# Cross-attention keys split and transferred in three thirds, the first two ahead of the last scores that read the buffer

### What is the reference?

```python
H = 16
def mha(q, k, v):                      # per batch: q 100 x 128, k and v 1444 x 128
    qh = q.reshape(B, Nq, H, d); kh = k.reshape(B, k.shape[1], H, d); vh = v.reshape(B, v.shape[1], H, d)
    scores = jnp.einsum('bqhd,bkhd->bhqk', qh, kh) / jnp.sqrt(jnp.asarray(d, q.dtype))
    attn = jax.nn.softmax(scores, axis=-1)
    out = jnp.einsum('bhqk,bkhd->bqhd', attn, vh)
    return out.reshape(B, Nq, C)
...
kv = context @ kv_w + kv_b
```

### Which lines change?

GpSimd splits the keys block by block: all four operations on one third before the next third. The key transfers go out by thirds as well, six for each third, and those of the first two thirds wait only for the scores of batch b-1 up to eight units before its last. Units 16 to 23 read chunks 8 to 11, which is the last third. The number of packing transfers for a batch grows by 2 * TERMS = 12.

```diff
-            NPACK = (MROWS + 2 * TERMS) * 16
+            NPACK = (MROWS + 4 * TERMS) * 16
...
-                                sp.wait_ge(score_ps, at(b * NU))
-                                for j in range(TERMS):
-                                    sp.wait_ge(kparts_ready, at(p * NKPART + (3, 9, 12)[K_PART[j]]))
-                                    sp.sem_inc(passed, 1)
-                                    sp.dma_start(kx[rp][term_rows(j), :, :], kp[K_PART[j]][:, :]).then_inc(packed_in, 16)
+                                for t in range(3):
+
+                                    sp.wait_ge(score_ps, at(b * NU - 8 if t < 2 else b * NU))
+                                    for j in range(TERMS):
+                                        k = slice(t * TBLK, (t + 1) * TBLK)
+                                        sp.wait_ge(kparts_ready, at(p * NKPART + 4 * t + (1, 3, 4)[K_PART[j]]))
+                                        sp.sem_inc(passed, 1)
+                                        sp.dma_start(kx[rp][term_rows(j), :, k], kp[K_PART[j]][:, k]).then_inc(packed_in, 16)
...
                                     klink(pool.tensor_copy(kp[0][:, k], krest[:, k]))
-                                for k in ks:
                                     klink(pool.tensor_tensor(krest[:, k], krest[:, k], kp[0][:, k], ALU.subtract))
                                     klink(pool.tensor_copy(kp[1][:, k], krest[:, k]))
-                                for k in ks:
                                     klink(pool.tensor_tensor(kp[2][:, k], krest[:, k], kp[1][:, k], ALU.subtract))
```

### What did one profiled run look like?

The page is one execution under the profiler, slowest core; times in us unless marked ns, Lnnn a source line. Parts: engine busy times, 40 slices in busy tenths (PEclk is TensorE's granted clock), DMA queues, the critical chain, the costliest instruction groups (busy, mean ns, idle before and its releaser), DMA issues. The chain is left out here.

```text
span 5119.3 us, 164404 instructions
## 1 busy us (share of the span) xinstructions
PE 4290.9 (84%) x66734; PEld 2534.8 (50%) x66734; DVE 3840.5 (75%) x7190; ACT 3057.9 (60%) x6807; POOL 1919.2 (37%) x2298
## 2 busy tenths in 40 slices
PE   4769999999975758999999987687864999999997
PEld 3535555555533524555555543366542555555553
DVE  3878888888834867888988874443346898888885
ACT  1536777777742525777777773233432777777775
POOL 2233333333202236565655620000005565555650
PEclk7569999999986568999999998688976999999998
DMA  1224444444300214443444420255003344444431
GB/s 45 62 52 103 111 101 103 101 106 106 75 3 21 62 34 95 103 100 87 100 97 96 100 49 2 73 171 147 1 8 78 87 101 93 95 100 92 100 81 34
DMA packets 377236, 406.32 MB, mean 79 GB/s; under 512 B 111260, under 2 KB 293916, under 8 KB 376232
## 3 DMA queue, kind: packets, MB, share of 16 engines
q1 hardware_dynamic: 376488, 395.82, 33.8%
HBM read 131.28 MB, written 2.25 MB: 26 GB/s over the span
## 5 line engine op out<-in xcount | busy, mean ns | idle before, releaser
L1370 DVE TRANSPOSE_TENSOR_REDUCE cross_block_max<-cross_psum 128x25 f32<-128x800 f32 x2304 | 2267.2, 1004 | 395.6 <-PE cross_psum L1178 355.9
L1310 ACT ACTIVATE cross_prob<-cross_psum 128x400 f32<-128x400 f32 x4608 | 2065.4, 501 | 452.5 <-PE cross_psum L1222 280.3
L1234 PE MATMUL cross_psum<-cross_prob,cross_v_and_ones 128*32 128x200 f32 x18432 | 1276.8, 348 | 76.9 <-DVEq L585 68.2
L1178 PEld LDWEIGHTS cross_psum<-cross_q_packed,cross_k_packed 64*128 64x128 bf16 x18432 | 480.4, 95 | 918.9 <-DVE cross_block_max L1370 477.4
L1178 PE MATMUL cross_psum<-cross_q_packed,cross_k_packed 64*128 64x100 bf16 x18432 | 829.4, 209 | 125.0 <-DVE cross_block_max L1370 116.2
L1222 PE MATMUL cross_psum<-cross_q_packed,cross_k_packed 64*128 64x100 bf16 x18432 | 819.9, 206 | 56.2 <-ACT cross_prob L1310 33.5
L1124 POOL CAST cross_k_part<-cross_k_rest 128x512 bf16<-128x512 f32 x288 | 177.0, 615 | 1252.7 <-ACT cross_k_rest L1283 1252.2
L1222 PEld LDWEIGHTS cross_psum<-cross_q_packed,cross_k_packed 64*128 64x128 bf16 x18432 | 545.1, 94 | 172.7 <-ACT cross_prob L1310 78.4
L1234 PEld LDWEIGHTS cross_psum<-cross_prob,cross_v_and_ones 128*32 128x32 f32 x18432 | 367.4, 108 | 277.7 <-DVEq L585 77.6
L1201 PE MATMUL cross_psum<-cross_ctx_channels,weights 128*128 128x512 f32 x576 | 343.9, 682 | 35.0 <-DMA cross_ctx_channels<-in_ctx_t 18.7
L1126 POOL TENSOR_TENSOR cross_k_rest<-cross_k_rest,cross_k_part 128x512 f32<-128x512 f32 x288 | 333.9, 1159 | 51.9 <-POOL cross_k_part L1127 34.5
(11 more groups left out here) (210 smaller groups left out, 4922.4 us busy)
## 6 DMA issues: line engine op xcount, KB each, us to landing
cross_k_packed<-cross_k_part SPq DMA_DIRECT2D x576, 384.0 KB
cross_ctx_tokens<-in_ctx_n SPq DMA_DIRECT2D x64, 704.0 KB, 4.6
attend_ctx_channels<-in_ctx_t SPq DMA_DIRECT2D x32, 722.0 KB, 8.3
cross_ctx_channels<-in_ctx_t SPq DMA_DIRECT2D x32, 704.0 KB, 5.3
attend_ctx_tokens<-in_ctx_n SPq DMA_DIRECT2D x32, 665.5 KB
cross_q_packed<-cross_q_part SPq DMA_DIRECT2D x576, 25.0 KB
self_q_packed<-self_q_part SPq DMA_DIRECT2D x96, 100.0 KB
self_k_packed<-self_k_part SPq DMA_DIRECT2D x96, 100.0 KB
```

What stands on the lines that cost most here:

```text
L1178: mm = pe.matmul(flat[:, o:o + TOK], kx[rn][rows, pr, k0:k0 + P], qx[rn][rows, pr, :], start=True, stop=True, tile_position=(a * SLOT, 0))
L1234: mm = pe.matmul(ps[32 * j:32 * j + 32, SUM, half_ * 2 * TOK:(half_ + 1) * 2 * TOK], v[rv][:, c0:c0 + 32], prob[:, k % PROBS, :, j * TOK:( ...
L1310: act.activation(prob[:, k % PROBS, a, :], ps[:, bank_of("S", u, a, r), 0:GT], ACT.Exp, scale=ISQ).then_inc(prob_ready, 1)
L1370: dve.tensor_reduce(bmax[:, u, :], flat[:, base:base + 2 * GT].rearrange("p (k i) -> p k i", i=32), AX.X, ALU.max, apply_transpose=True).t ...
```

### What were the times without the change?

| | |
|---|---|
| median of three runs | 5116.03 us (5112.25 to 5123.25) |
| profiled execution | 5121.11 us, span 5119.3 us |
| granted TensorE clock, mean | 0.892 |
| TensorE matmul busy | 4290.9 us (84%) |
| VectorE busy | 3840.5 us (75%) |
| ScalarE busy | 3057.9 us (60%) |
| GpSimd busy | 1919.2 us (37%) |
| DMA packets, bytes | 377236, 406.32 MB |

### Did it help?

The edit saved 0.74% of the run time.

The changed kernel took 5077.73 us (median of four runs, 5071.18 to 5087.58) beside 5119.64 us for the kernel before (four runs): ratio 0.9926, 95% interval 0.9913 to 0.9939, so 42 us faster. The execution profiled after has a time of 5087.58 us and a span of 5085.6 us, 33.7 us shorter than the span of before.

A forecast was written before the change was run, and what follows sets the result against it. The prediction took the cross-attention loops to be bound by TensorE and the maxima chain between TensorE and VectorE. With 0 us in steady batches and 3 us saved at stage starts, 5116 - 3 = 5113 us, range 5099 to 5129 us.

The forecast's parts named there:

- the keys' landing: Cross-attention loops: arrival of the packed keys was not the bound; only one wait, 1.5 us, ended with a packing transfer.
- GpSimd's order: Key split on GpSimd: the same twelve operations in another order, so the change removes nothing.
- the transfers that the change moves therefore end before anybody asks for them: Key transfers in the cross attentions: they land before use, since only one 1.5 us wait ended with a packing transfer.
- 0 us in the steady batches: Cross-attention batches away from the stage starts: the change was to save 0 us.
- idle time that ended with nothing visible: TensorE before instructions reading the packed keys: 485.1 us in 1268 short gaps, beside 593.5 us ended by block maxima.
- smaller packets were not dearer: DMA engines: 2.7 KB packets took 0.21 us, 0.87 KB packets 0.050 us, 13 against 17 bytes per ns.
- The longer issue of the queue: Key transfers' queue: twelve more issues at 0.77 us are 9 us, mostly while it waited for the last scores.
- strongest case on the slow side: First cross stage: extra issues and packets push packed queries past the next maxima, 1 us in some 30 batches, giving 5146 us.
- The stage starts: Three stage starts: a last transfer of a third instead of a whole part can save 1 to 2 us each.

### Why was the prediction wrong?

It said 5113 us and no change; the kernel took 5077.73 us, 42 us less than before.

The main cause: in the first cross attention TensorE ran out of program. Six key transfers of 384 KB, issued within 6.6 us, kept the DMA engines' share at 1.0 for some 12 us of each period; the 16 KB packets that bring TensorE's unrolled program (256 instructions each) then came too late, and TensorE stood still for 0.7 to 2.1 us in the middle of a group of matmuls, always at the same place of a packet and until 2.2 to 3.1 us after the next one had started. With eighteen transfers of 128 KB, two thirds of them sent early, the same bytes take a little longer and the share stays at 0.78 or less while the keys go out; gaps of over 0.5 us inside groups fell from 18 to none, periods from 31.6 to 34.9 us down to 31.6 to 31.9, and the stage from 1010.6 to 977.0 us, which is all but 0.1 us of the difference of the two profiled spans (33.7 us). Of these 33.6 us, 25.9 are gaps of over 0.15 us at that place of a packet (32.0 us before, 6.1 after). Part of the rest is the clock: after three of the stalls, of 1.8 to 2.1 us, it was granted at 0.50 for 3.4 us each.

- Right: the keys' landing bounded nothing. TensorE's waits for a packing transfer were 1.5 us before and 2.2 us after. GpSimd's order brings nothing: with it alone the kernel took 5126.66 us beside 5117.62 us, which is even 9 us more and stood in no term of the prediction.
- The step that failed: "the transfers that the change moves therefore end before anybody asks for them", and so 0 us in the steady batches. That nobody waits for a transfer's data does not mean that it costs nobody. TensorE's idle time that ended with nothing visible (485.1 us in 1268 gaps before instructions that read the packed keys) was quoted as short gaps and given no cause. Its longest gaps, up to 2.1 us, were the stalls for the program, and they sat in and right after the stretches where the DMA share was 1.0. The prediction quoted a share of 96.6% with keys in flight and used it only for the price of a packet.
- Half right: smaller packets were not dearer. The prediction had read 17 bytes per ns for the self attention's small packets and 13 for the keys' large ones, and that pointed the right way: with keys in flight a packet took 0.21 us for 2.75 KB before and 0.62 x 160 / 1765 = 0.056 us for 0.91 KB after, 13 against 16 bytes per ns. The prediction did not draw from it that the engines would have room left.
- The longer issue of the queue (by the prediction 9 us, most of it while the queue waited for the last scores anyway; measured, 12 to 14 us for the keys instead of 6.6) was called hidden. It is, but only because of the early start: with the same eighteen transfers all sent after the last scores the kernel took 5102.93 us, its stalls inside groups gone (2 left) but 50.4 us of waits for late queries in their place. The prediction's strongest case on the slow side, queries pushed past the start of the next maxima, was thus a real mechanism, which the early start averts.
- The early start is not enough either: with two thirds early but in one piece the kernel took 5104.72 us, full engines and stalls early in the period (11 inside groups, one of them 1.40 us). So 15 us come from thirds alone, 13 us from the early start with coarse pieces, and both together bring 42 us.
- The stage starts: 1 to 2 us each had been put; the first shift row came at 395.8 us before and 396.1 us after, and the stretches between the cross attentions (last shift row of one to first of the next) took 555.5 and 891.4 us before, 556.0 and 897.0 us after, so nothing was saved there.

A rival for the stalls, the context load that joins the burst, fell: with its large transfer cut from 704 to 64 KB the kernel before took 5113.71 us (ratio 0.9995, 0.9985 to 1.0005). That bursts alone make stalls was seen from the other side, with 2.3 MB of unread DRAM to DRAM traffic added to each period of the changed kernel: 5143.57 us, with 33 stalls inside groups where there had been none; 25.5 us of waits for late queries were part of that.

That the missing thing is the program rests on the traces: all 95 gaps of over 0.5 us inside groups, in the first cross attention of the seven kernels that ran, came at one of two neighbouring places out of the 256 instructions of a packet. It was not tried by changing the program's size.

Open: the medians differ by 42 us and the profiled spans by 33.7 us, the profiled run of the changed kernel being the slowest of its four. Full engines and large packets went together: every kernel with more than two such stalls had packets of 2 to 3 KB and stretches at a share of 1.0, and no run separates the two. In the two other cross attentions, whose share also stood at 1.0 (2044 to 2054 us), there were 5 and 2 such gaps before, at the same places of a packet, and none after; why so few was not tried. TensorE has more slack there (busy 738 of 800 us in the second, against 773 of 800 in the first).

### What carries over to other kernels?

In an unrolled kernel the program travels over the same DMA engines as the data (here 534 packets of 16 KB for TensorE). A test for such a stall is to count the engine's instructions up to each gap: gaps that all fall at one place of the packets are waits for the program. Where TensorE sets the pace, look for stretches at a DMA share of 1.0 and for "nothing visible" gaps that split a group of matmuls without a wait: such a burst can cost time though nobody waits for its data, and the cure here was to meter it (smaller transfers) and to start it early enough that the longer issue does not push what follows in the queue. The Trainium skill ("DMA: Bandwidth & Descriptors", section "Rules for kernel authors") advises to join many small transfers into one large one; here the cut from 384 to 128 KB lowered the rate over the burst from about 200 to about 160 GB/s, which nobody waited for, and made the kernel faster, so for this burst the measurement decides the other way.

### What did the runs show of the hardware that was not expected?

- The engines' share is not the rate. In stretches of 2 us, keys between buffers of SBUF moved at about 200 GB/s both at a share of 1.05 (packets of 2 and 3 KB) and at 0.78 (packets of 1 KB). Over the run the data queue's share was 33.8% with whole transfers, 34.4% with 2 KB packets and 29.4% with 1 KB ones, for the same 396 MB.
- A stall can cost more than itself. After the stall of 2.02 us in the kernel before, the granted clock fell for some 3 us to its lower level (0.50, that is 1.2 GHz):

```profile
1267.00:1269.00 2.00, 1.31 (x33) 0.73 (x28) 2.00 (x3) 1.17 (x3) 0.00 (x0) 1.00 0.64 159
1269.00:1271.00 2.00, 0.81 (x17) 0.40 (x18) 0.34 (x1) 0.48 (x2) 0.00 (x0) 0.98 0.11 18
1271.00:1273.00 2.00, 2.00 (x38) 1.23 (x38) 1.02 (x1) 1.32 (x4) 0.00 (x0) 0.50 0.00 0
1273.00:1275.00 2.00, 2.00 (x42) 0.95 (x36) 1.43 (x2) 1.14 (x3) 0.00 (x0) 0.67 0.03 8
```

- A stall ended 2.2 to 3.1 us after the start of a program packet, in each of the 95 gaps (901.4 to 904.48 and 1267.6 to 1270.19 us before; with two thirds early in one piece 789.1 to 792.10 us), so that much passes between the packet's start and its first instruction.
- GpSimd's order reaches VectorE. The cast of the shift rows (50 partitions x 32) took 173 ns in the kernel before and 1146 ns in the changed one (medians of 96). In 90 of the 96 it took over 0.4 us there and ended 31 to 36 ns after a float32 subtraction of GpSimd; before, none did. That is 86 us more of VectorE's busy time in the run. It may be behind the 9 us that the new order alone cost; no run tried that.
